# Attention scores as three f16 products, other engines for the key halves, and a new place for the weight splits

**Profiler page.** One profiled execution on the slowest core, in us unless ns is written; L12 is line 12 of the kernel. 1 busy time (PEld: TensorE's weight loads), 2 busy tenths in 40 slices (PEclk: granted clock), 3 DMA queues, 4 the chain that ended last, 5 costly groups with the idle time before them and its releaser, 6 DMA issues.

```text
span 968.5 us, 38133 instructions
## 1 busy us (share of the span) xinstructions
PE 886.0 (91%) x16376; PEld 649.3 (67%) x16376; DVE 630.1 (65%) x1324; ACT 585.9 (60%) x783; POOL 678.0 (70%) x843
## 2 busy tenths in 40 slices
PE   3779699999999999999998776899999999999997
PEld 2437467776777677777766333687778778778786
DVE  6445356666666666666664465777878877887765
ACT  3415446565655556565655363877767777677774
POOL 8564867877787787778774155899988998998120
PEclk9968889999999999999999888999999999999999
DMA  7100111011111101111201000001001010000000
GB/s 275 35 33 3 34 66 63 32 63 63 47 48 63 63 32 63 63 57 39 107 0 47 0 1 0 2 2 45 22 24 45 1 45 1 3 0 2 11 12 19
DMA packets 10272, 37.10 MB, mean 38 GB/s; under 512 B 1112, under 2 KB 4824, under 8 KB 9184
## 3 DMA queue, kind: packets, MB, share of 16 engines
q1 hardware_dynamic: 9776, 35.39, 10.8%
q10 hardware_dynamic: 432, 0.81, 0.3%
HBM read 35.28 MB, written 0.92 MB: 37 GB/s over the span
## 4 chain that ended last, share of the span: by engine, by line
PE 75%; ACT 7%; issue 6%; DVE 6%; POOL 5%; DMA 1%; ACTq 0%; SPq 0%; POOLq 0%; DVEq 0%
PE psum L1028 64%; PE psum L1135 6%; PE psum L1112 3%; ACT q_region L582 2%; ACT q_region L690 2%; DVE q_region L951 2%; POOL t_hi L392 1%; ACT q_region L695 1%; POOL t_lo L394 1%; DVE stats L734 1%; ACT z_tm L569 1%; POOL ln_scale L383 1%; DMA x_tm<-in_x 1%; DVE part_max L776 1%; ACT q_region L619 1%
## 5 line engine op out<-in xcount | busy, mean ns | idle before, releaser
L776 DVE TENSOR_REDUCE part_max<-psum 112x1 f32<-112x500 f32 x384 | 242.7, 674 | 132.3 <-PE psum L1028 132.3
L619 ACT ACTIVATE q_region<-psum 125x1792 f32<-125x1792 f32 x96 | 159.9, 1666 | 97.6 <-PE psum L1028 97.6
L951 DVE TENSOR_TENSOR q_region<-q_region 128x1792 f16<-128x1792 f32 x64 | 137.4, 2147 | 83.0 <-ACT q_region L695 82.8
L690 ACT ACTIVATE q_region<-psum,b_fold 128x448 f32<-128x448 f32 x256 | 145.4, 633 | 70.5 <-PE psum L1028 69.2
L443 POOL TENSOR_TENSOR q_region<-q_region,ones 128x500 f16<-128x500 f32 x96 | 97.8, 1019 | 120.5 <-ACT q_region L582 120.5
L1028 PE MATMUL psum<-q_region 128*112 128x128 f16 (+2 forms) x1920 | 168.6, 246 | 0.0
L1028 PEld LDWEIGHTS psum<-q_region 128*112 128x112 f16 (+1 forms) x1920 | 128.3, 124 | 31.3 <-issue 0.8
L392 POOL TENSOR_SCALAR t_hi<-t 128x1500 f16<-128x1500 f32 x32 | 127.8, 3995 | 0.0
L695 ACT CAST q_region<-q_region 128x1792 f16<-128x1792 f32 x64 | 107.9, 1686 | 2.0
L1028 PEld LDWEIGHTS psum<-q,q_region 32*125 32x125 f32 x3072 | 105.5, 187 | 0.1
L1135 PE MATMUL psum<-q_region 125*32 125x56 f32 x6144 | 103.9, 217 | 1.1 <-issue 1.1
(11 more groups left out here) (173 smaller groups left out, 1702.2 us busy)
## 6 DMA issues: line engine op xcount, KB each, us to landing
t<-in_ctx_t SPq DMA_DIRECT2D x32, 750.0 KB, 4.2
w_raw<-in_w SPq DMA_DIRECT2D x8, 1024.0 KB, 4.8
x_tm<-in_x SPq DMA_DIRECT2D x4, 224.0 KB, 6.6
out<-x_tm SPq DMA_DIRECT2D x4, 224.0 KB, 2.5
squares_s<-in_squares ACTq DMA_DIRECT2D x1, 576.0 KB, 4.8
dense_s<-in_dense SPq DMA_DIRECT2D x1, 512.0 KB, 11.1
rows_s<-in_rows ACTq DMA_DIRECT2D x1, 201.0 KB, 6.9
b_raw<-in_b SPq DMA_DIRECT2D x8, 2.0 KB
```

Of the source, the lines that this page charges most:

```text
L619: nc.scalar.activation(probs[ring][0:KP, :, :], psum[0:KP, 0:STRIPS, 0:QW], ACT.Exp).then_inc(prob_done, 1)
L690: nc.scalar.activation(h32[par][:, q, :], bank[q][:, 0:CW], ACT.Gelu, scale=1.0 / WS, bias=b1_fold[l % 2][:, k:k + 1]).then_inc(gelu_done, 1)
L776: V.tensor_reduce(out=part_max[0:PAIR, st, r:r + 1], in_=bank[M_BANKS[k]][0:PAIR, 0:KW], axis=AX.X, op=ALU.max).then_inc(max_read, 1)
L951: V.tensor_tensor(h_lo[par], h32[par], h_hi[par], sub).then_inc(hlo_done, 1)
```

**Starting point.**

| what | value |
|---|---|
| time, median of 3 | 974.58 us (972.82 to 975.88) |
| profiled execution: time, span | 970.32 us, 968.5 us |
| PE / DVE / ACT / POOL busy | 886.0 / 630.1 / 585.9 / 678.0 us |
| PE in the chain that ended last | 75% of the span |
| one attention step (from one `t_hi` cast at 298.82 us to the next at 312.90) | 14.08 us |
| busy from 296.70 to 310.77 us: PE / DVE / ACT / POOL | 13.74 / 9.05 / 8.47 / 10.64 us |

**Computes.**

```python
qh = (x @ wq.T + bq).reshape(Bx, N, H, d).transpose(0, 2, 1, 3)
kh = (memory @ wk.T + bk).reshape(Bx, -1, H, d).transpose(0, 2, 1, 3)
vh = (memory @ wv.T + bv).reshape(Bx, -1, H, d).transpose(0, 2, 1, 3)
a = jax.nn.softmax(jnp.einsum('bhnd,bhmd->bhnm', qh, kh) / jnp.sqrt(jnp.float32(d)), axis=-1)
ca = jnp.einsum('bhnm,bhmd->bhnd', a, vh).transpose(0, 2, 1, 3).reshape(Bx, N, Cx)
...
h = jax.nn.gelu(jnp.einsum('ebsh,ehf->ebsf', xe, w1) + b1[:, None, None, :], approximate=False)
y = jnp.einsum('ebsf,efh->ebsh', h, w2) + b2[:, None, None, :]
```

**Change tried.** The f32 scores (`k32` times `q32`) become three f16 products: low keys times high queries, high times high, high times low. ScalarE writes the high half of each key third and then its f32 form from PSUM; GpSimd subtracts to get the low half. `k32` is one buffer instead of two. The first key third of b+2 is projected before the third group of scores instead of after it, and ScalarE copies it before the third exponential. The context cast and one other copy on GpSimd get a second scalar operand. The eight weight pieces go in fours into the last two steps.

```diff
--- before.py
+++ after.py
@@ -112,8 +112,9 @@
             at[0] += words
             return v if dt is f32 else v.bitcast(dt)
 
-        k32 = [early(NKEY + 4) for i in range(2)]
+        k32 = early(NKEY + 4)
         k16 = [early((NKEY + 4) // 2, f16) for i in range(2)]
+        k_lo = [early((NKEY + 4) // 2, f16) for i in range(2)]
         v_own = [early(KT * 2 * P).rearrange("p (t h w) -> p t h w", t=KT, h=HEADS) for i in range(2)]
         probs = [early(GT * QW).rearrange("p (s n) -> p s n", s=STRIPS) for i in range(2)]
 
@@ -123,7 +124,7 @@
         t_lo = [sb(f"t_lo{i}", [P, NKEY], f16) for i in range(2)]
         qo = sb("qo", [P, B, PAIR])
         q16 = [sb(f"q16_{i}", [P, PAIR], f16) for i in range(2)]
-        q32 = [sb(f"q32_{i}", [P, PAIR]) for i in range(2)]
+        q_lo = [sb(f"q_lo{i}", [P, PAIR], f16) for i in range(2)]
         part_max = sb("part_max", [P, STRIPS, GROUPS])
         neg_max = sb("neg_max", [P, STRIPS])
         shift16 = [sb(f"shift16_{i}", [P, PAIR], f16) for i in range(2)]
@@ -187,11 +188,11 @@
 
         y_tr, y_tr_evac, sa_mm, sa_added, z_tr, z_tr_evac = (sem(n) for n in ("y_tr", "y_tr_evac", "sa_mm", "sa_added", "z_tr", "z_tr_evac"))
 
-        q_mm, q_done, q16_done, q32_done = sem("q_mm"), sem("q_done"), sem("q16_done"), sem("q32_done")
+        q_mm, q_done, q16_done, qlo_done = sem("q_mm"), sem("q_done"), sem("q16_done"), sem("qlo_done")
 
 
         kv_split, t_cast, t_split = sem("kv_split"), sem("t_cast"), sem("t_split")
-        k_mm, k_done, k16_done, v_mm, v_done = (sem(n) for n in ("k_mm", "k_done", "k16_done", "v_mm", "v_done"))
+        k_mm, k_done, k16_done, klo_done, v_mm, v_done = (sem(n) for n in ("k_mm", "k_done", "k16_done", "klo_done", "v_mm", "v_done"))
         max_mm, max_read, neg_ready, shift_mm, shift_ready = (
             sem(n) for n in ("max_mm", "max_read", "neg_ready", "shift_mm", "shift_ready"))
         score_mm, prob_done, pv_mm, o_copied = (sem(n) for n in ("score_mm", "prob_done", "pv_mm", "o_copied"))
@@ -389,7 +390,7 @@
                 if not (is_int(b) and b < 2):
                     pool.wait_ge(v_mm, (b - 1) * GROUPS)
                 T(t_gate[:, :], ones32[:, 0:1], ones32[:, 0:1], mul)
-                nc.gpsimd.tensor_scalar(t_hi[par][:, :], t32[par][:, :], 1.0, None, mul).then_inc(t_cast, 1)
+                nc.gpsimd.tensor_scalar(t_hi[par][:, :], t32[par][:, :], ones32[:, 0:1], 1.0, mul, mul).then_inc(t_cast, 1)
                 pool.wait_ge(t_cast, b + 1)
                 T(t_lo[par][:, :], t32[par][:, :], t_hi[par][:, :], sub).then_inc(t_split, 1)
 
@@ -440,21 +441,22 @@
 
                     pool.wait_ge(k_done, b * GROUPS + (r + 1))
                     keys = slice(r * KW, (r + 1) * KW)
-                    T(k16[par][:, keys], k32[par][:, keys], ones32[:, 0:1].to_broadcast([P, KW]), mul).then_inc(k16_done, 1)
-                    if r == 0:
+                    T(k_lo[par][:, keys], k32[:, keys], k16[par][:, keys], sub).then_inc(klo_done, 1)
+                    if r == 1:
                         pool.wait_ge(q_done, b // CB + 1 if is_int(b) else CHUNKS)
                         nc.gpsimd.tensor_copy(q16[par][:, :], one(qo, b)[:, 0:PAIR]).then_inc(q16_done, 1)
-                nc.gpsimd.tensor_copy(q32[par][:, :], one(qo, b)[:, 0:PAIR]).then_inc(q32_done, 1)
+                        pool.wait_ge(q16_done, b + 1)
+                T(q_lo[par][:, :], one(qo, b)[:, 0:PAIR], q16[par][:, :], sub).then_inc(qlo_done, 1)
 
             def sequence(b, par):
                 if not (is_int(b) and b >= B - 2):
                     split_t(b + 2, par)
                     to_halves(b + 2, par)
-                if is_int(b):
-                    if b == 0:
+                if is_int(b) and b >= B - 2:
+                    if b == B - 2:
                         split_ready(0)
-                    for k in range(2):
-                        split_piece(0, 2 * (b if b < 2 else b - (B - 4)) + k)
+                    for k in range(EXPERTS):
+                        split_piece(0, EXPERTS * (b - (B - 2)) + k)
 
             to_halves(0, 0)
             to_halves(1, 1)
@@ -541,7 +543,7 @@
                     else:
                         normalise_e(f[0], f[1], lambda i: y_grp[0:TP, i, :])
 
-                        TS(y_tm[0:TP, chunk(f[2]), :], y_grp[0:TP], 1.0, None, mul).then_inc(y_saved, 1)
+                        TS(y_tm[0:TP, chunk(f[2]), :], y_grp[0:TP], ones32[0:TP, 0:1], 1.0, mul, mul).then_inc(y_saved, 1)
                 if l < LAYERS - 1:
                     if g == 0:
                         split_ready(l + 1)
@@ -575,11 +577,15 @@
                 a = {} if gain is None else {"scale": gain[:, 0:1], "bias": gain[:, 1:2]}
                 nc.scalar.activation(f_t[:, c * CW:(c + 1) * CW], bank[bank_i][:, 0:CW], ACT.Identity, **a).then_inc(s, 1)
 
-            def key_copy(b, par):
-
-                for r in range(GROUPS):
+            def key_copy(b, par, r0=0, r1=GROUPS):
+
+                for r in range(r0, r1):
                     act.wait_ge(k_mm, b * GROUPS + (r + 1))
-                    nc.scalar.activation(k32[par][:, r * KW:(r + 1) * KW], bank[K_BANKS[r]][:, 0:KW], ACT.Copy, scale=1.0 / WS).then_inc(k_done, 1)
+                    psum_keys, keys = bank[K_BANKS[r]][:, 0:KW], slice(r * KW, (r + 1) * KW)
+                    nc.scalar.activation(k16[par][:, keys], psum_keys, ACT.Copy, scale=1.0 / WS).then_inc(k16_done, 1)
+                    if not is_int(b, 0):
+                        act.wait_ge(klo_done, (b - 1) * GROUPS + (r + 1))
+                    nc.scalar.activation(k32[:, keys], psum_keys, ACT.Copy, scale=1.0 / WS).then_inc(k_done, 1)
 
             def value_copy(b, par, g0=0, g1=GROUPS):
 
@@ -634,9 +640,12 @@
                 probabilities(b, 1, 1 - par)
                 if not is_int(b, B - 1):
                     value_copy(b + 1, 1 - par, 1, GROUPS)
+                keys = not (is_int(b) and b >= B - 2)
+                if keys:
+                    key_copy(b + 2, par, 0, 1)
                 probabilities(b, 2, par)
-                if not (is_int(b) and b >= B - 2):
-                    key_copy(b + 2, par)
+                if keys:
+                    key_copy(b + 2, par, 1, GROUPS)
 
             seq_pairs(act, sequence)
             copy_sums(B - 1)
@@ -1102,7 +1111,8 @@
             def scores(b, par, g):
 
                 if g == 0:
-                    pe.wait_ge(q32_done, b + 1)
+                    pe.wait_ge(qlo_done, b + 1)
+                    pe.wait_ge(klo_done, b * GROUPS + GROUPS)
                     pe.wait_ge(shift_ready, b + 1)
                 if not (is_int(b, 0) and g == 0):
 
@@ -1113,10 +1123,12 @@
                                      shift16[par][rows, None, :].to_broadcast([SR, GT, PAIR]), start=True, stop=False)
                 for i in range(GT):
                     t = GT * g + i
-                    for st in range(STRIPS):
-                        rows = slice(st * SR, (st + 1) * SR)
-                        last = mm(bank[st][0:KP, i * PAIR:(i + 1) * PAIR], k32[par][rows, t * KP:(t + 1) * KP],
-                                  q32[par][rows, :], False, i == GT - 1)
+                    terms = (k_lo, q16), (k16, q16), (k16, q_lo)
+                    for n, (k, q) in enumerate(terms):
+                        for st in range(STRIPS):
+                            rows = slice(st * SR, (st + 1) * SR)
+                            last = mm(bank[st][0:KP, i * PAIR:(i + 1) * PAIR], k[par][rows, t * KP:(t + 1) * KP],
+                                      q[par][rows, :], False, i == GT - 1 and n == 2)
                 last.then_inc(score_mm, 1)
 
             def weighted(b, par, g, ring, i0=0, i1=GT):
@@ -1255,11 +1267,11 @@
                     pe.wait_ge(v_done, b * GROUPS + (GROUPS + 2))
                     value_tiles(b + 1, 1 - par, 2)
                     maxima(8)
-
-                scores(b, par, 2)
                 if keys:
                     pe.wait_ge(v_done, b * GROUPS + 2 * GROUPS)
                     key_rows(b + 2, par, 0)
+
+                scores(b, par, 2)
                 if more:
                     maxima(10)
                 weighted(b, par, 1, 1 - par)
```

**Predicted.** The prediction took TensorE's order of work to set the time of the attention steps. From 974.6 us it took 19 for 29 steps and 9.5 for the start waits, and added 1 for early copies: 947 us, range 931 to 962.

**Effect.** Run time went up by 11.9%.

The changed kernel took 1,090.67 us (median of four, 1,084.19 to 1,095.57) against 974.68 us before: a ratio of 1.1188 (95% interval 1.1125 to 1.1251), 116 us slower. The profiled execution has a span of 1,093.8 us.

The account below looks back on a forecast made before the run.

Parts of the forecast that it names:

- If an f16 strip matmul costs the same 32.5 ns as an f32 pass: Score groups, strongest slow case: 1.56 us a group, 1.56 more a step, about 1,010 us; chance of slower 0.05.
- 0.3 us less a group, 0.9 us a step: Attention scores on TensorE: 48 f16 pairs at 0.6 to 0.75 us replace 32 f32 passes at 1.04 us.
- twelve sets: Score matmuls of one group: twelve sets of four f16 pairs in strips, together costing 0.6 to 0.75 us.
- 0.2 to 0.3 us of the 0.9 to be lost: Steady steps: loss to ScalarE's doubled key copies, partly eased by the early key third, leaving 0.65 us a step gained.
- 9.5 us for TensorE's two waits in the first steps: Start: both waits for the context's low part go with weight pieces moved and the cast shortened, saving 9.5 us.
- The doubled copies before the first step cost 1 us: Start, before the first attention step: ScalarE's doubled key copies add 1 us.

**Why the forecast of 947 us was wrong.**

**The main cause, which the forecast did not have in it.** The forecast priced the new scores by the time of their matmuls alone and put the number of instructions at nothing. With 48 pairs of a load and a matmul in a group where 32 f32 passes had been, TensorE's loop over attention steps grew from 1,511 to 1,703 instructions, and it was fetched again on every pass, behind the branch. The proof goes both ways. The old kernel with 96 one-column matmuls more in the body, the same 1,703 instructions, went from 972.58 to 1,122.25 us with nothing else changed. The changed kernel with its loop written out fell from 1,090.67 to 990.03 us, and with one of three products left out, 1,511 instructions again, it took 970.56. Written out, the old kernel took 974.34, so that edit is neutral. The queue of instruction fetches had 46 packets in the kernels whose loop has the old body size and 165 in the changed and the padded one.

Fetching by itself is cheap here. The two kernels with the loop written out fetched 121 and 133 packets in all, and the old one lost nothing by it. What costs here is a branch back to code that has to be fetched, and the cost is more than the stop. In one pass TensorE's loads stood for 3.06 and 2.19 us, and then it ran at half clock for about 9 us; that pass took 37.8 us (314.07 to 351.85) where two clean steps take 28.6. What in a fetch behind a branch takes 3 us, the traces do not show: a packet moves as the stop begins, the next as it ends.

The Trainium skill, in "Runtime: NRT & Kernel Launch", section "Instruction fetch mechanics", gives TensorE's buffer as 2,048 instructions, refilled in sequence in blocks of 256 and with no instruction cache, and says that a taken branch to a place outside the current window of two blocks forces a fetch. The stop at the branch agrees. The window does not, by these traces: a body of 1,511, nearly six such blocks, was branched back to with next to no fetch (3 packets in 280 us), and one of 1,703, which is under 2,048, was fetched on each pass, with about 9 packets.

**"If an f16 strip matmul costs the same 32.5 ns as an f32 pass", the forecast's way to the slow side, at 1,010 us.** Wrong mechanism. 48 pairs took 0.83 us, 17 ns each. The way to the slow side was no duration but a number of instructions, and a reading of the durations alone could not find it.

**"0.3 us less a group, 0.9 us a step".** Too large. From a group's first load to the maxima behind it, 0.95 us became 0.83: 0.12 a group, 0.36 a step. The forecast put twelve sets at 0.6 to 0.75 us and compared that with the 1.04 us during which f32 loads were running, which overlaps what follows. Nor can 0.12 a group be taken for the gain in every group: in the old kernel with two f16 products and nothing else the same stretch is 0.86 and 0.95 us in two groups of a step, with a gap before the maxima, and yet the step fell by 0.60 (14.08 to 13.48). What three products give without the rest of the change, no run shows.

**"0.2 to 0.3 us of the 0.9 to be lost" to the doubled copies and the early key third.** Too small, and this was enough to turn the steady step's gain into a loss. With two f16 products and nothing else of the change, a step took 13.48 us (953.7 us in all); with two products and the change's copies and order it took 14.19. That is 0.7 us a step. TensorE's matmuls wait 0.29 us for ScalarE to clear bank 7 at the early third, and 0.60 us before the first maxima, until ScalarE's doubled copies and GpSimd's f16 queries, which the change put later, have both ended. The first is nearly made up for by a wait of 0.27 us a step that the old kernel has at a later key third; most of the 0.7 us is then the second. The forecast let the early third save time, and no run shows that it does. With all three products, a clean step took 14.31 us against 14.08, so even without a fetch at a branch the steps give nothing.

**9.5 us for TensorE's two waits in the first steps, which the shorter cast and the moved weight pieces were to end.** Right in kind and too low. The cast of 1,500 columns, put at 1.8 to 2.1 us, took 1.51. The two parts, put into the old kernel alone, took 16.5 us off. TensorE also kept its full clock where it had been at 0.83 and 0.77 around the waits, which is most likely a part of the rest.

**"The doubled copies before the first step cost 1 us".** Too low. The first scores began at 76.07 us instead of 70.34, and at 68.20 in the old kernel with the two GpSimd parts, which the change has as well: about 8 us are lost there. 3.6 us of it show as one wait: `k32` is one buffer now, and ScalarE's copy of the second sequence's first key third stood that long until GpSimd had subtracted the first sequence's. With this the changed kernel without its third product adds up, as an estimate: 972.6, less 16.5 for GpSimd's parts, 8 more at the start and 3 more for 29 steps of 0.11 us give 967 us, against 970.56 measured.

**What stays open.** The changed kernel with the loop written out still stops now and then for up to 1.9 us in straight-line code, which the old kernel written out does not (its steps take 14.01 us from 133 us on), though both fetch at about the same rate. These stops, with the low clock behind them, are about 14 us of its 990. Why it has them was not tried. Nor was it tried where between 1,511 and 1,703 the limit lies, or whether the position of the body in the program matters.

**What to carry to other kernels.**

Before a change that replaces few instructions by more in a hardware loop, count the body on each engine, and read the instruction queue in the DMA part of the page. In a kernel that runs a loop, packets in a steady stretch (67 here, against 3) mean that the body is fetched again on each pass; in code that is written out they are normal (56), and the old kernel lost nothing by them. A stop of some microseconds at a loop's branch can cost TensorE its clock as well; here 5 us of stops became 9 us a pass. And try the parts of a bundle one by one: two parts of this one gave 16.5 us by themselves, while the bundle lost 116.

**What the runs showed that was not expected.**

- A loop of 1,511 TensorE instructions runs with next to no fetches and one of 1,703 is fetched on each pass, about 9 packets of 16.4 KB, with 2.7 to 3.6 us at the branch and 1.3 to 2.5 us a little later (passes from 140 to 545 us).
- Fetching straight-line code cost nothing that shows: 121 packets instead of 46 in the old kernel, at 974.34 us against 972.58.
- GpSimd's f32 to f16 cast of 1,500 columns takes 3,995 ns with one scalar multiply and 1,510 with two, the first by a column and the second by a constant.
- The view of waits named GpSimd's subtraction as the releaser of the 3.06 us stop. The padded old kernel, which has no such subtraction, had the same stop with no releaser named, and so had one pass of the changed kernel itself (2.88 us at 403.54). A releaser that ends near a stop is not its cause until the program's waits say so.
